# Gated cross-attention and mixture of experts on one core: weight chunks in other units, two experts loaded early, three up-bias buffers, gathers four ahead, tile loops written out

## The edit

The weight chunks go from units 0 to 7 of turns 1 and 2 to units 1 to 5 and 7 of turn 0 and units 0 to 3 and 7 of turns 1 and 2. Expert 0 and three quarters of expert 1 are loaded at the start of the last turn; for this, attention buffers are laid out in another order and some share memory. Up biases have three buffers. Gathers run four tiles ahead and read their indices in place. Tiles 16 to 38 are written out on every engine. The first unit's values and queries go to other PSUM banks. Routing pieces change their places, in the last turn and behind the first tiles. The core of the diff:

```diff
-AHEAD = 3
+AHEAD = 4
-EARLY_E, NO_OT_E = 4, 6
+CHUNK_UNITS = ([(0, k) for k in (1, 2, 3, 4, 5, 7)] + [(i, k) for i in (1, 2) for k in (0, 1, 2, 3, 7)])
+EARLY_E = 5
+RING = 3
-ROUTE = {(4, "c"): ("best",), (4, "end"): ("second",), (5, "c"): ("ranks",), (5, "end"): ("weights", "rows")}
+ROUTE = {(4, "c"): ("best",), (4, "end"): ("second",), (5, "b"): ("weights",), (5, "c"): ("ranks",), (5, "end"): ("rows",)}
-AFTER_TILE = {0: [("zT", 0), ("zT", 1)], 1: [("LG",)], 3: [("CT",)]}
-ROUTE_AFTER = {1: "best", 2: "second", 3: "ranks", 4: "weights", 5: "rows"}
-EXP_AFTER, OTHERS_AFTER, ENTRIES_AFTER, ROWS_AFTER, COLUMNS_AFTER = 3, 7, 6, 10, 11
+AFTER_TILE = {0: [("zT", 0), ("zT", 1)], 1: [("LG",)], 2: [("CT",)]}
+ROUTE_AFTER = {1: ("best", "second"), 2: ("weights", "ranks"), 3: ("rows",)}
+EXP_AFTER, OTHERS_AFTER, ENTRIES_AFTER, ROWS_AFTER, COLUMNS_AFTER = 1, 4, 4, 8, 9
...
-            b_up = sb("b_up", [P, 2, 2 * H], F32, moe)
+            b_up = sb("b_up", [P, RING, 2 * H], F32, moe)
...
+            def load_early():
+                sp.dma_start(wu[:, 0, :].bitcast(F32), w_parts[0]).then_inc(ld_e[0], 16)
+                for piece in range(3):
+                    at = slice(piece * WU, piece * WU + WU)
+                    sp.dma_start(wu[:, 1, at].bitcast(F32), w_parts[1][:, at]).then_inc(ld_e[1], 16)
...
                     if last_turn and k == 0:
                         store_parts(CHUNKS - 1)
+                        sp.wait_ge(parts_st, 32 * CHUNKS)
+                        sp.wait_ge(bs_done, i * 2 + 2)
+                        load_early()
+                    if last_turn and k == 5:
+                        load_res(B, B - 1)
...
             sp.wait_ge(pj_ready, pj_at(B - 1, PAIRS - 2, ("V", 1)) + 1)
-            load_up(0)
-            load_res(B, B - 1)
-            for e in range(1, EARLY_E):
+            load_up(1, [3])
+            for e in range(2, EARLY_E):
                 load_up(e)
-            sp.wait_ge(exp_done, B * TURN_SLOTS)
-            load_up(EARLY_E)
...
             def gather(t, j):
                 wait(pool, x_ready, t - (UNROLL - 1))
-                nc.gpsimd.tensor_copy(idx[:, j:j + 1], tok_u[:, t:t + 1] if isinstance(t, int) else tok_u[:, bass.ds(t, 1)]
-                                      ).then_inc(idx_ok, 1)
-                pool.wait_ge(idx_ok, t + 1)
-                tick(1, t)
                 nc.gpsimd.indirect_dma_start(
                     out=xg[:, j, :], out_offset=None, in_=known(z_dram, t),
-                    in_offset=bass.IndirectOffsetOnAxis(ap=idx[:, j:j + 1], axis=0)).then_inc(xg_ld[j], 16)
+                    in_offset=bass.IndirectOffsetOnAxis(ap=tok_u[:, t:t + 1], axis=0)).then_inc(xg_ld[j], 16)
...
-            with pool.Fori(EARLY // UNROLL, LOOP_END // UNROLL) as m:
-                for j in range(UNROLL):
-                    gather(m * UNROLL + (j + AHEAD), (j + AHEAD) % UNROLL)
-                    add(m * UNROLL + j, j)
-            for t in range(LOOP_END, NT):
+            for t in range(EARLY, NT):
                 if t + AHEAD < NT:
                     gather(t + AHEAD, (t + AHEAD) % UNROLL)
                 add(t, t % UNROLL)
...
                 if last_turn and (k, half) == (6, 0):
                     steps.append(full_tiles())
-                if last_turn and (k, half) == (6, 1):
+                if last_turn and (k, half) == (7, 0):
                     steps.append(early_counts(steps[-1]))
+                if last_turn and (k, half) == (7, 1):
                     steps.append(place_early(steps[-1]))
-                if last_turn and (k, half) == (7, 0):
-                    steps.append(early_rows(steps[-1]))
...
             for k, half in DRAIN:
                 duo(B, k, half, main=False)
+                if (k, half) == (0, 0):
+                    steps.append(early_rows(steps[-1]))
...
+                if first and k == 0:
+                    pe.wait_ge(w_first["v"], 1)
+                    for v_half in range(2):
+                        proj_v(v_half, 0, tps[v_half], v0_ready)
```

More of the change, by code:

```diff
@@ L92, in order_of @@
     return ("Q", "K") if k == PAIRS - 1 else ("K", "Q")
-ROUTE = {(4, "c"): ("best",), (4, "end"): ("second",), (5, "c"): ("ranks",), (5, "end"): ("weights", "rows")}
+ROUTE = {(4, "c"): ("best",), (4, "end"): ("second",), (5, "b"): ("weights",), (5, "c"): ("ranks",), (5, "end"): ("rows",)}
 EXP_AT = (5, 0)
-ROUTE_STEPS = {"best": 6, "second": 6, "ranks": QC + 2, "weights": 4, "rows": 2 * TOPK}
-AFTER_TILE = {0: [("zT", 0), ("zT", 1)], 1: [("LG",)], 3: [("CT",)]}
-ROUTE_AFTER = {1: "best", 2: "second", 3: "ranks", 4: "weights", 5: "rows"}
-EXP_AFTER, OTHERS_AFTER, ENTRIES_AFTER, ROWS_AFTER, COLUMNS_AFTER = 3, 7, 6, 10, 11
+ROUTE_STEPS = {"best": 6, "second": 6, "weights": 4, "ranks": QC + 2, "rows": 2 * TOPK}
+AFTER_TILE = {0: [("zT", 0), ("zT", 1)], 1: [("LG",)], 2: [("CT",)]}
+ROUTE_AFTER = {1: ("best", "second"), 2: ("weights", "ranks"), 3: ("rows",)}
+EXP_AFTER, OTHERS_AFTER, ENTRIES_AFTER, ROWS_AFTER, COLUMNS_AFTER = 1, 4, 4, 8, 9
 DRAIN = [(0, 0), (0, 1), (1, 0)]
@@ L125, in v_work @@
         return [] if last_turn and k == PAIRS - 1 else [(0, (k + 1) % PAIRS)]
-    return [(0, 0), (1, 0)] if first and k == 0 else [(1, k)]
+    return [] if first and k == 0 else [(1, k)]
 FIRST = {"k": P, "q": P, "v": 2 * P}
@@ L158, in chunk_at @@
 def chunk_at(i, k):
-    return (i - 1) * PAIRS + k if i in (1, 2) else None
+    return CHUNK_UNITS.index((i, k)) if (i, k) in CHUNK_UNITS else None
 def after_last(i):
@@ L279, in build @@
         tile_e = sb("tile_e", [1, P], I32)
-        rows = sb("rows", [P, P, 2])
+        rows = z3T[:, 0, 0:2 * P].rearrange("p (q c) -> p q c", c=2)
         tok_u = sb("tok_u", [P, NT], U32)
@@ L285, in build @@
         with attn:
-            wh = {n: sb(f"w{n}_hi", [P, DC, INNER], F32R, attn) for n in "kqv"}
-            wl = {n: sb(f"w{n}_lo", [P, DC, INNER], F32R, attn) for n in "kqv"}
+            part_raw = sb("part_raw", [P, 2, WU], F32, attn)
+            part_hi = sb("part_hi", [P, 2, WU], F32R, attn)
             ctx_raw = sb("ctx_raw", [P, DC, S], F32, attn)
@@ L290, in build @@
             xn = sb("xn", [P, DC, S], F32, attn)
+            wh = {n: sb(f"w{n}_hi", [P, DC, INNER], F32R, attn) for n in "kqv"}
+            wl = {n: sb(f"w{n}_lo", [P, DC, INNER], F32R, attn) for n in "kqv"}
             c_hi = sb("c_hi", [P, DC, S], F32R, attn)
@@ L294, in build @@
             x_lo = sb("x_lo", [P, DC, S], F32R, attn)
+            wo = sb("wo", [P, PAIRS, D], F32, attn)
+            oT = sb("oT", [P, PAIRS, S], F32, attn)
             q_hi = sb("q_hi", [P, 2, S], F32R, attn)
@@ L367, in build @@
         ld_w2 = [sem(f"ld_w2_{m}") for m in range(2)]
-        ld_b_up, ld_b_down = ([sem(f"{n}{r}") for r in range(2)] for n in ("ld_b_up", "ld_b_down"))
+        ld_b_up = [sem(f"ld_b_up{r}") for r in range(RING)]
+        ld_b_down = [sem(f"ld_b_down{r}") for r in range(2)]
         experts_ok = sem("experts_ok")
-        idx_ok, idx_add_ok = sem("idx_ok"), sem("idx_add_ok")
         xT_hi_ok = sem("xT_hi_ok")
@@ L386, in build, with q_bank @@
                "v": prob[:, SLOTS + 2:SLOTS + 4].rearrange("p r h s -> p (r h s)").rearrange("p (c n) -> p c n", c=DC)}
+        def q_bank(i, k):
+            return ops if isinstance(i, int) and (i, k) == (0, 0) else pj
         def hrows(h):
@@ L403, in expert @@
         def expert(eng, t):
-            at = tile_e[0:1, t:t + 1] if isinstance(t, int) else tile_e[0:1, bass.ds(t, 1)]
-            return eng.value_load(at, min_val=0, max_val=E - 1)
+            return eng.value_load(tile_e[0:1, t:t + 1], min_val=0, max_val=E - 1)
         def load_b_up(eng, t, e):
-            wait(eng, h0_read, t - 1)
-            eng.dma_start(b_up[:, t % 2, :], b_exp[e, 0:2 * H].broadcast_to([P, 2 * H])).then_inc(ld_b_up[t % 2], 16)
+            wait(eng, h0_read, t - RING + 1)
+            eng.dma_start(b_up[:, t % RING, :], b_exp[e, 0:2 * H].broadcast_to([P, 2 * H])).then_inc(ld_b_up[t % RING], 16)
         def load_b_down(eng, t, e):
@@ L483, in turn @@
                     n = chunk_at(i, k)
[L484 to L488, removed]
+                    if n:
+                        store_parts(n - 1)
                         if n + 1 < CHUNKS:
@@ L496, in turn @@
                         store_parts(CHUNKS - 1)
+                        sp.wait_ge(parts_st, 32 * CHUNKS)
[3 more added lines that the diff above has]
+                        load_res(B, B - 1)
+            load_raw(0)
+            load_raw(1)
             turn(0, first=True)
@@ L501, in _, with load_up @@
             turn(B - 1, last_turn=True)
-            def load_up(e):
-                sp.dma_start(wu[:, e, :].bitcast(F32), w_parts[e]).then_inc(ld_e[e], 16)
+            def load_up(e, pieces=range(4)):
+                at = slice(pieces[0] * WU, pieces[-1] * WU + WU)
+                sp.dma_start(wu[:, e, at].bitcast(F32), w_parts[e][:, at]).then_inc(ld_e[e], 16)
             def load_down(m):
```

(122 more changed lines are left out.)

49 lines of the change are left out of this document (16 added, 33 removed).

## The computation

```python
# x (4, 512, 256), ctx (4, 512, 256); 16 heads of 64; 8 experts, top 2, H = 512
def attention(x, context):
    xn = layernorm(x) * gamma + beta
    q, (k, v) = xn @ w_q, split(context @ w_kv)           # 16 heads each
    attn = softmax((q * 64 ** -0.5) @ k.T)
    return (concat_heads(attn @ v) @ w_out + b_out) * tanh(gate)
def ffn(x):
    logits = x @ gate_w.T + gate_b
    top_v, top_i = top_k(logits, 2)
    h0, h1 = x @ w0[e].T + b0[e], x @ w1[e].T + b1[e]     # for every expert e
    out_e = (h0 * silu(h1)) @ w2[e].T + b2[e]
    return sum over the two of softmax(top_v) * out_e[top_i]
x = x + tanh(g_xattn) * attention(layernorm(x), ctx)
x = x + tanh(g_ffn) * ffn(layernorm(x))
```

## Baseline

| | |
|---|---|
| time, median of 3 runs | 872.6 us (872.57 to 874.91) |
| the profiled execution's own time | 874.28 us |
| its span | 872.5 us |
| PE busy | 794.7 us (91%) |
| DVE, POOL, ACT busy | 511.7, 469.2, 429.7 us |
| mean granted TensorE clock | 0.97 |
| longest chain, share of PE | 69% |
| DMA | 98.22 MB |

### Its profile

The page is one execution under the profiler, slowest core; times in us unless marked ns, Lnnn a source line. Parts: engine busy times, 40 slices in busy tenths (PEclk is TensorE's granted clock), DMA queues, the critical chain, the costliest instruction groups (busy, mean ns, idle before and its releaser), DMA issues.

```text
span 872.5 us, 14007 instructions
## 1 busy us (share of the span) xinstructions
PE 794.7 (91%) x4494; PEld 572.2 (66%) x4495; DVE 511.7 (59%) x977; ACT 429.7 (49%) x972; POOL 469.2 (54%) x419
## 2 busy tenths in 40 slices
PE   3799999999988999998899999969989679999994
PEld 2567666676665667675566766544767567888883
DVE  4666566747677674767765567773546434555552
ACT  4456676636655753674665365643124223333331
POOL 5755544535556963555694244463225575666662
PEclk9999999999999999999999999999989799999998
DMA  7200003213322531321230000067996356666662
GB/s 231 84 1 1 1 1 121 97 49 111 108 73 73 169 121 49 121 98 72 73 98 1 25 25 2 1 230 300 365 336 164 98 131 163 170 174 172 169 175 50
DMA packets 42155, 98.22 MB, mean 113 GB/s; under 512 B 6096, under 2 KB 25808, under 8 KB 41072
## 3 DMA queue, kind: packets, MB, share of 16 engines
q1 hardware_dynamic: 32304, 84.31, 27.8%
q0 software_dynamic: 8640, 10.53, 6.9%
q10 hardware_dynamic: 1152, 2.62, 0.9%
HBM read 70.93 MB, written 26.51 MB: 112 GB/s over the span
## 4 chain that ended last, share of the span: by engine, by line
PE 69%; DVE 12%; ACT 6%; DMA 6%; issue 3%; POOL 2%; ACTq 0%; POOLq 0%; SPq 0%; DVEq 0%
PE proj L1327 14%; PE trans L1402 12%; PE attn_out L1391 10%; PE scores L1327 8%; PE scores L1412 8%; PE attn_out L1565 6%; PE proj L1364 5%; ACT prob L758 3%; DVE nmax L1151 3%; DMA b_up<-in_b_exp 2%; DMA out_x<-yw,idx_add 1%; DMA xg<-z_dram,idx 1%; PE scores L1557 1%; PE scores L1364 1%; DVE probT L1163 1%
## 5 line engine op out<-in xcount | busy, mean ns | idle before, releaser
L597 POOL TENSOR_TENSOR prob<-prob,rsum 128x1024 f32<-128x1024 f32 x128 | 242.1, 1896 | 252.5 <-DVE rsum L1157 251.3
L758 ACT ACTIVATE prob<-scores,nmax 128x512 f32<-128x512 f32 x256 | 174.6, 692 | 158.0 <-DVE nmax L1151 157.9
L1402 PEld LDWEIGHTS trans<-ident,prob 128*128 128x128 f32 x1024 | 116.3, 143 | 59.3 <-issue 40.6
L1151 DVE TENSOR_REDUCE nmax<-scores 128x2 f32<-128x1024 f32 x128 | 150.6, 1218 | 7.5 <-PE scores L1412 6.9
L1402 PE MATMUL trans<-ident,prob 128*128 128x128 f32 x1024 | 140.4, 280 | 8.7 <-ACT probT L766 7.7
L1327 PE MATMUL scores<-wu,xT_hi 128*128 x312 | 122.7, 435 | 6.7 <-DVE xT_lo L929 6.5
L1391 PE MATMUL attn_out<-probT,v_sb 128*64 128x512 f32 x512 | 124.3, 606 | 0.1
L1163 DVE COPY probT<-trans 128x512 f32<-128x512 f32 x128 | 88.0, 687 | 57.4 <-PE trans L1402 56.8
L681 POOL DMA_INDIRECT out_x<-yw,idx_add x39 | 62.6, 1605 | 70.7 <-ACT yw L860 46.9
L766 ACT COPY probT<-trans 128x512 f32<-128x512 f32 x128 | 76.4, 597 | 44.7 <-PE trans L1402 44.7
L1565 PE MATMUL attn_out<-w,aT 128*128 x312 | 78.0, 395 | 3.4 <-ACT aT L855 1.7
(11 more groups left out here) (187 smaller groups left out, 1368.9 us busy)
## 6 DMA issues: line engine op xcount, KB each, us to landing
b_up<-in_b_exp SPq DMA_DIRECT2D x35, 512.0 KB, 3.9
wu<-w_parts_dram SPq DMA_DIRECT2D x8, 2048.0 KB, 16.7
part_raw<-in_w_exp SPq DMA_DIRECT2D x16, 512.0 KB, 3.7
w_parts_dram<-part_hi SPq DMA_DIRECT2D x16, 512.0 KB, 3.2
w_parts_dram<-part_raw SPq DMA_DIRECT2D x16, 512.0 KB, 2.6
b_down<-in_b_exp SPq DMA_DIRECT2D x35, 128.0 KB, 3.1
w<-in_w_exp SPq DMA_DIRECT2D x2, 2048.0 KB, 9.7
z<-in_x SPq DMA_DIRECT2D x4, 512.0 KB, 6.0
```

The costliest lines, as they stand in the source:

```text
L597: nc.gpsimd.tensor_tensor(pv, pv, rsum[:, r, :].unsqueeze(2).broadcast_to([P, 2, S]), ALU.mult).then_inc(p_ready, 1)
L758: e = nc.scalar.activation(prob[:, g % 8, h, :], sc[:, s % 2, h, :], ACT.Exp, bias=nmax[:, g % 8, h:h + 1], scale=1.0, accum_out=ssum[:, g ...
L1151: nc.vector.tensor_reduce(nmax[:, g % 8, :], sc[:, s % 2, :, :], axis=AX.X, op=ALU.max, negate=True).then_inc(max_done, 1)
L1402: last = nc.tensor.transpose(tps[h][:, qc * P:(qc + 1) * P], prob[:, v % 2 * SLOTS + qc, h, kc * P:(kc + 1) * P], ident[:, :])
```

## On the chip

New time over old: 0.9722, so faster.

The kernel after takes 849.4 us (median of 4 executions, 846.4 to 854.51), against 873.75 us for the kernel before on the same chip (872.57 to 877.89). The ratio is 0.9722, with a 95% interval of 0.9682 to 0.9762, so 24.35 us are gone. The profiled execution has a span of 849.9 us against 872.5, and a mean clock of 0.981 against 0.97. On the chip of the first four experiments the kernel before took 869.83 to 885.73 us, and on that of the last two 868.57 to 880.02 us, so these are read by their ratios to it and by their traces, not by single times. Ratios are taken from each kernel's fast executions alone; the profiled one of the kernel with the chunks put back, 870.02 us, was a slow one.

A forecast was written before the change was run, and what follows sets the result against it. The prediction took TensorE to bound the kernel nearly everywhere, busy 794.7 of 872.5 us. Its terms, 14 + 3 + 3 + 2 - 4 = 18 us off 872.6, gave 854.6, say 855 us, range 842 to 868.

The forecast's parts named there:

- The term for the chunks: Units 4 to 6, where routing runs: chunks leave, and 3 of 15.4 us of projections waiting for k_lo go.
- The step that failed: Three stretches between 560 and 700 us: 14 of 22.0 us idle time and 3 us of the clock's loss go.
- The early load of experts 0 and 1: Loaded a turn early, they take 4 MB out of the stretch where DMA is 0.95 busy; no size of its own.
- The third bias buffer: An up bias can be asked for one tile sooner, where the chain waits 10.41 us for one.
- The 7.90 us gather wait: Between 560 and 700 us: a fourth gather, no index copy and entries two tiles earlier remove most of it.
- The prediction's way to slower: First tiles starve, entries in tiles 4 to 7 crowd GpSimd, 7.90 us wait twice; near 880 us, slower given 0.07.
- The spread routing: Last turn: routing spread further acts on the 7.7 us that transposes wait for ScalarE's probabilities.
- the first unit's own banks: First values projections get their own banks: 2 of their 2.7 us wait go.
- Loops written out: Said to save little, since steady tiles are bound by TensorE; no size given.
- The 4 us charged for the later first table: First tile table asked for only behind the first half of the drain, which may delay tile 0; 4 us lost.

The follow-up runs named there:

- the first four experiments: Chunks put back in the kernel after, 0.9878; chunks moved alone, 0.9853, or subtraction one slot later, 0.9893, in the kernel before; experts loaded late in the kernel after, 0.9712.
- the last two: Each against the kernel after: two up-bias buffers in place of three, 850.46 us, ratio 0.9708; second table's columns one tile later, 844.84 us, ratio 0.9633.

## Afterwards

### Why the prediction was right in its time, and where it missed

The forecast was 855 us with a range of 842 to 868 and a chance of 0.88 for faster; the kernel takes 849.4 us. The sign held and the time lies in the range, but two large terms of its sum were wrong and nearly cancelled: 3 us where 13.2 were won, and 17 us where 2.6 were. That the sum came out near the time is luck.

**The main cause.** Most of the gain comes from moving the weight chunks out of units 4 to 6 of turns 1 and 2. In the kernel before, the subtraction on GpSimd that makes a chunk's low part (2.4 us) ran beside VectorE's routing steps at the ends of units 4 and 5. Two steps that take 0.19 and 0.16 us alone stood until it ended and took 2.30 and 2.09 us; the next unit's maxima, exponentials and projections came late, TensorE waited up to 2.9 us twice a turn, and the granted clock fell to a mean of 0.92 and 0.89 in the units behind. Each turn lost 6.5 to 6.7 us, 13.2 of the 23.1 between the two traces. With the chunks' move done alone in the kernel before, the ratio to the kernel before was 0.9853, 12.9 us of 877.45; with it undone alone in the kernel after it was 0.9878, not 0.9722, so 13.7 us came back; with only that subtraction moved one score slot in the kernel before, units 4 to 6 of the two turns won 12.3 us, the clock in units 5 and 6 of turn 1 was 1.00, and the ratio was 0.9893.

**The term for the chunks: 3 us, mis-sized by a factor of four.** The prediction saw the place (the units where routing runs, and 15.4 us in which projections wait for `k_lo`, the low part that VectorE makes; 2.5 us are left after) but took a fifth of the waits, and did not ask what held VectorE. The list of waits had 15.4 us in ten waits, the longest 2.9; one look at the timeline ahead of such a wait would have shown a step of 32 elements that takes 2.30 us. It also left out the clock here, to which 2.7 of turn 1's 6.7 us are put down (an estimate from its means): with the waits went the 0.92 and 0.89, and the units ran at 1.00.

**The step that failed: 17 us from the stretches between 560 and 700 us.** The prediction took two thirds of TensorE's 22.0 us of idle time there, 14, and a third of what the clock lost, 3. From the last turn's unit 6 to tile 0 nothing was won (72.8 us before, 73.0 after), and from tile 0 to tile 12 only 2.8 us (92.0 to 89.2). That is 2.6 us where 17 were forecast. Single traces scatter here, but not by that much: from tile 0 to tile 12 the three kernels with the old tile part took 92.0, 94.7 and 88.5 us, and the five with the new one 89.2, 96.6, 87.5, 86.5 and 86.0.

- The early load of experts 0 and 1 was named first, and said to take 4 MB out of the stretch; expert 0 and three quarters of expert 1 are 3.5 MB. With them loaded late again tile 1 came at the same distance, 5.9 us, and the ratio was 0.9712 against 0.9722: no gain can be seen from it.
- The third bias buffer did take away the 10.41 us wait. With two buffers it is back at 10.39 us, and tile 1's step is 12.5 us and not 6.0. But the kernel with two buffers took 850.46 us and was level by tile 10. The time won at tile 1 was turned into waiting later: the first add takes 12.31 us to land in the kernel after, each add waits for the one before it, and so the second starts 14.3 us behind tile 0's mark as it did before, when the bias held it. The forecast took the bias wait as time won and did not ask what would end last once it was gone. No run moved the adds, so how much hangs on them stays open.
- The 7.90 us gather wait went from the chain (TensorE's waits for gathers fell from 8.2 to 5.8 us over the span), and a wait of 8.9 us for the second table came in its place. Table entries now go out behind tiles 4 to 7, the adds there take up to 8.39 us to land against 4.6 to 5.4 us for the three ahead of them, and the table's read stands behind the last. That the entries slow the adds is not shown: no run moved the entries alone. With the table used one tile later the wait was 2.8 us, tiles 3 to 12 took 64.0 us and not 67.9, and the ratio was 0.9633. The prediction's way to slower was that entries behind tiles 4 to 7 crowd GpSimd's queue and cost a wait of 7.90 us twice: one wait of that size came, for the table, and it did not outweigh the rest.
- The spread routing was to act on the 7.7 us in which transposes wait for ScalarE's probabilities: 6.7 us of it are left.

**The smaller terms.** For the first unit's own banks 2 us were taken; by turn 1 the traces are 4.3 us apart, and 2.1 to 3.4 us in the four other kernels with that part, none of which changed it alone. The 2.7 us wait for v_sb is gone from the list, and the clock from 25 to 60 us is 1.00, before 0.95. Loops written out were held to save little: from tile 16 to tile 35 it is 98.0 us against 100.1, so 2.1 us. From tile 12 to the last tile the three kernels with loops took 135.2, 137.3 and 142.4 us, and all five with the tiles written out 132.1, the one with two bias buffers too: the gain is 3 us at least, and these five do not scatter. The deeper gathers act there as well and were not separated from it. The 4 us charged for the later first table did not come: tile 0 is as far behind unit 6 as before, and TensorE waited for no table and no gather ahead of it.

Summed by what was measured: 4.3 at the start, 13.2 in units 4 to 6 of turns 1 and 2, 2.8 from tile 0 to 12, 3.1 from there to the last tile (135.2 to 132.1), and -0.3 for all the rest makes 23.1.

### What to carry to other kernels

When TensorE waits often for the same short VectorE result, read VectorE's own timeline ahead of the wait: a step that took over ten times its usual length and ended with a GpSimd operation was held by it here, and moving that operation by one slot gave back 12.3 us in the units concerned. A wait that is removed is worth only what reaches the next meeting point: ask which serial chain (here, by the traces, adds that wait for each other, then a table read) sets that point. Compare two traces by marks in the work, since equal windows of time showed 22 us of idle time both times and hid that other work stood there.

### What the runs showed of the hardware

- A VectorE step over 4 elements (two SBUF operands) took 2.09 us beside a GpSimd subtraction of 2.38 us and 0.16 us without it. A VectorE operation over 512 elements with one operand in PSUM took 0.69 us beside the same subtraction, as without.
- A step with a single SBUF tensor was stretched as well: beside the moved subtraction and the GpSimd operation behind it two normalising steps of VectorE took 2.85 us, where four took 1.43 us in the kernel before.
- Two waits of up to 2.9 us in a turn cost more than their length: the mean granted clock was 0.92 and 0.89 in the stretches of 20.5 and 15.8 us in which they fell. With the chunks moved, and with the subtraction alone moved, it was 1.00.
- A bias of 512 KB asked for while expert weights were landing took 10.41 us in the kernel before (DMA share 1.01 from 630 to 643 us) and 10.39 us with two buffers; one asked for at 643.54 us in the latter, with a DMA share of 0.61 from 640 to 650 us, took 3.84 us.
- The first add of 128 rows, in the same crowded stretch, took 12.31 us to land in the kernel after, and the next three 4.58 to 5.37 us.
